# A recommender tower: output of 480 samples by VectorE's weighting and one matmul, the last 32 with samples on partitions and a store of their own

## The diff under test

The output of the first 480 samples: VectorE multiplies the second layer's output by the output weights and adds its two halves (`weighted`), and one matmul with a column of ones sums over the partitions. This matmul stands after the last contraction step instead of before it. The last chunk's Relu and its sum are done in two halves. The last 32 samples: in the second dense layer the samples' activations are the stationary operand, so the result has the samples on 32 partitions and the 256 outputs as columns; the bias comes in by a matmul with a row of ones ahead of it, and one VectorE instruction does Relu, the weighting and the sum to one number for each partition. The 480 outputs are stored from one partition as soon as they are copied, the last 32 by a store of their own from 32 partitions. Two more transfers at the start bring the bias and the output weights as rows, and four more memsets prepare the rows and the column of ones.

```diff
@@ -73,10 +73,11 @@
 DENSE = 16
 LATE = B - SB
 COLS = [(0, LATE), (LATE, B)]
-H1_AT, H2_AT, Y_AT, H1_DIRECT_AT = 4, 6, 8, 9
-
-
-def tower(nc, ids, table_starts, x_index, x_row, h_row, row_key, dense_t, table, w0a, w0b, w1, wt1, b1, wt2, b2, wt3, out):
+CUR1_PARTS = [(0, NC // 2), (NC // 2, NC)]
+H1_AT, H2_AT, Y_AT, H1_DIRECT_AT = 4, 6, 9, 9
+
+
+def tower(nc, ids, table_starts, x_index, x_row, h_row, row_key, dense_t, table, w0a, w0b, w1, wt1, b1, wt2, b2, wt3, b2_row, wt3_row, out):
     with ExitStack() as ctx:
         def sb(name, shape, dt=F32):
             return ctx.enter_context(nc.sbuf_tensor(name, shape, dt))
@@ -120,12 +121,22 @@
         zin_b = sb("zin_b", [P, B])
         h1_sb = sb("h1_sb", [P, M1, B])
         h2_sb = sb("h2_sb", [P, M2, B])
-        y_sb = sb("y_sb", [1, B])
+        y_sb = sb("y_sb", [1, LATE])
+
+
+        ones = sb("ones", [P, 1])
+        weighted = sb("weighted", [P, M2, LATE])
+        one_row = sb("one_row", [P, SB])
+        b2_row_sb = sb("b2_row_sb", [P, H2])
+        wt3_row_sb = sb("wt3_row_sb", [SB, H2])
+        late_sb = sb("late_sb", [SB, H2])
+        y_late = sb("y_late", [SB, 1])
 
         acc0 = [bank(f"acc0_{n}") for n in range(2)]
         acc1 = [bank(f"acc1_{n}") for n in range(2)]
         h1_ps = [bank(f"h1_ps{n}") for n in range(M1)]
         h2_ps = acc0
+        late_ps = acc0[0]
         y_ps = acc1[CH % 2]
         warm_ps = acc1[0]
         h0_ps = h1_ps
...
@@ -220,9 +236,11 @@
                         rows[:, first:first + D].rearrange("(j k) d -> j k d", k=TAIL_F),
                         e[TAIL_P:TAIL_END, c % ES, at:at + TAIL_F * D].rearrange("j (k d) -> j k d", d=D),
                     ).then_inc(x_stored[c % ES], 16)
-            sp.wait_ge(y_ready, len(COLS))
-            sp.dma_start(out, y_sb[:, :]).then_inc(stored, 16)
-            sp.wait_ge(stored, 16)
+            sp.wait_ge(y_ready, 1)
+            sp.dma_start(out[:, :LATE], y_sb[:, :]).then_inc(stored, 16)
+            sp.wait_ge(late_done, 1)
+            sp.dma_start(out[:, LATE:].rearrange("o b -> b o"), y_late[:, :]).then_inc(stored, 16)
+            sp.wait_ge(stored, 32)
 
         @block.gpsimd
         def _(pool):
@@ -307,23 +325,21 @@
                     if half:
                         ins.then_inc(h1_mm, 1)
 
-            def mlp_h2(part):
-                lo, hi = COLS[part]
+            def mlp_h2():
+                lo, hi = COLS[0]
                 for k in range(M1):
-                    pe.wait_ge(h1_ready, part * M1 + k + 1)
+                    pe.wait_ge(h1_ready, k + 1)
                     for m in range(M2):
                         ins = nc.tensor.matmul(h2_ps[m][:, lo:hi], wt2_sb[:, k, m * P:(m + 1) * P],
                                                h1_sb[:, k, lo:hi], start=(k == 0), stop=(k == M1 - 1))
                         if k == M1 - 1:
                             ins.then_inc(h2_mm, 1)
 
-            def mlp_y(part):
-                lo, hi = COLS[part]
-                for m in range(M2):
-                    pe.wait_ge(h2_ready, part * M2 + m + 1)
-                    ins = nc.tensor.matmul(y_ps[0:1, lo:hi], wt3_sb[:, m:m + 1], h2_sb[:, m, lo:hi],
-                                           start=(m == 0), stop=(m == M2 - 1))
-                ins.then_inc(y_mm, 1)
+            def mlp_y():
+                pe.wait_ge(row_zeroed, 2)
+                pe.wait_ge(weighted_ready, 1)
+                nc.tensor.matmul(y_ps[0:1, 0:LATE], ones[:, :], weighted[:, 1, :],
+                                 start=True, stop=True).then_inc(y_mm, 1)
 
             def pick(c):
                 pe.wait_ge(gathered[c], gathered_of(c))
@@ -367,18 +383,22 @@
                             mlp_h1(0, 1)
                         if k == H2_AT:
                             pe.wait_ge(h_ready, CH)
-                            mlp_h2(0)
+                            mlp_h2()
                         if k == Y_AT:
                             pe.wait_ge(cur1_ready, CH - 1)
-                            mlp_y(0)
+                            mlp_y()
                         if k == H1_DIRECT_AT:
                             pe.wait_ge(h1_ready, M1)
                             mlp_h1(1, 0)
+            pe.wait_ge(row_zeroed, 4)
+            pe.wait_ge(h2_ready, M2)
+            nc.tensor.matmul(late_ps[0:SB, 0:H2], one_row[:, :], b2_row_sb[:, :], start=True, stop=False)
             mlp_h1(1, 1)
-            pe.wait_ge(h2_ready, M2)
-            mlp_h2(1)
-            pe.wait_ge(y_ready, 1)
-            mlp_y(1)
+            for k in range(M1):
+                pe.wait_ge(h1_ready, M1 + k + 1)
+                ins = nc.tensor.matmul(late_ps[0:SB, 0:H2], h1_sb[:, k, LATE:], wt2_sb[:, k, :],
+                                       start=False, stop=(k == M1 - 1))
+            ins.then_inc(late_mm, 1)
 
         @block.scalar
         def _(act):
@@ -386,6 +406,7 @@
             act.dma_start(w0_ij[:, :, :], w0a).then_inc(w0_in, 16)
             act.dma_start(w0_ji[:, :, :], w0b).then_inc(w0_in, 16)
             act.wait_ge(zeroed, 3)
+            act.wait_ge(row_zeroed, 1)
             act.dma_start(wt1_a[0:DENSE, :], wt1[NF1 + L:, :]).then_inc(mlp_in, 16)
             act.dma_start(wt1_a[NF1:P, :], wt1[0:NF1, :]).then_inc(mlp_in, 16)
             act.dma_start(wt1_b[:, :], wt1[NF1:NF1 + L, :]).then_inc(mlp_in, 16)
@@ -394,6 +415,8 @@
             act.dma_start(wt3_sb[:, :], wt3).then_inc(mlp_in, 16)
             act.dma_start(b1_sb[:, :], b1).then_inc(mlp_in, 16)
             act.dma_start(b2_sb[:, :], b2).then_inc(mlp_in, 16)
+            act.dma_start(b2_row_sb[0:1, :], b2_row).then_inc(mlp_in, 16)
+            act.dma_start(wt3_row_sb[:, :], wt3_row.broadcast_to([SB, H2])).then_inc(mlp_in, 16)
 
             def take_h(c):
                 act.wait_ge(contracted, unit0(c, U0 - 1) + 1)
@@ -423,8 +446,9 @@
                 act.wait_ge(contracted, unit1(c, U1 - 1) + 1)
                 if c >= 2:
                     act.wait_ge(cur1_summed, c - 1)
-                nc.scalar.activation(cur1[:, c % 2, :], acc1[c % 2][:, :], ACT.Relu
-                                     ).then_inc(cur1_ready, 1)
+                for lo, hi in CUR1_PARTS if c == CH - 1 else [(0, NC)]:
+                    nc.scalar.activation(cur1[:, c % 2, lo:hi], acc1[c % 2][:, lo:hi], ACT.Relu
+                                         ).then_inc(cur1_ready, 1)
 
             def mlp(part):
                 lo, hi = COLS[part]
@@ -432,11 +456,13 @@
                     act.wait_ge(h1_mm, part * M1 + m + 1)
                     nc.scalar.activation(h1_sb[:, m, lo:hi], h1_ps[m][:, lo:hi], ACT.Relu,
                                          bias=b1_sb[:, m:m + 1]).then_inc(h1_ready, 1)
+                if part:
+                    return
                 for m in range(M2):
-                    act.wait_ge(h2_mm, part * M2 + m + 1)
+                    act.wait_ge(h2_mm, m + 1)
                     nc.scalar.activation(h2_sb[:, m, lo:hi], h2_ps[m][:, lo:hi], ACT.Relu,
                                          bias=b2_sb[:, m:m + 1]).then_inc(h2_ready, 1)
-                act.wait_ge(y_mm, part + 1)
+                act.wait_ge(y_mm, 1)
                 nc.scalar.activation(y_sb[:, lo:hi], y_ps[0:1, lo:hi], ACT.Copy).then_inc(y_ready, 1)
 
             def take_x(c):
@@ -504,14 +530,21 @@
                                         AX_X, ALU.add).then_inc(direct_summed, 1)
 
             def sum_cur1(c):
-                dve.wait_ge(cur1_ready, c + 1)
-                nc.vector.tensor_reduce(zin_b[:, c * SB:(c + 1) * SB],
-                                        cur1[:, c % 2, :].rearrange("p (b d) -> p b d", d=D),
-                                        AX_X, ALU.add).then_inc(cur1_summed, 1)
+                for n, (lo, hi) in enumerate(CUR1_PARTS if c == CH - 1 else [(0, NC)]):
+                    dve.wait_ge(cur1_ready, c + n + 1)
+                    ins = nc.vector.tensor_reduce(
+                        zin_b[:, c * SB + lo // D:c * SB + hi // D],
+                        cur1[:, c % 2, lo:hi].rearrange("p (b d) -> p b d", d=D), AX_X, ALU.add)
+                ins.then_inc(cur1_summed, 1)
 
             nc.vector.memset(zeros[:, :], 0.0).then_inc(zeroed, 1)
             nc.vector.memset(wt1_a[:, :], 0.0).then_inc(zeroed, 1)
             nc.vector.memset(zin_a[:, :], 0.0).then_inc(zeroed, 1)
+            nc.vector.memset(b2_row_sb[:, :], 0.0).then_inc(row_zeroed, 1)
+            nc.vector.memset(ones[:, :], 1.0).then_inc(row_zeroed, 1)
+            nc.vector.memset(one_row[:, :], 0.0).then_inc(row_zeroed, 1)
+            dve.wait_ge(row_zeroed, 3)
+            nc.vector.memset(one_row[0:1, :], 1.0).then_inc(row_zeroed, 1)
             dve.wait_ge(picks_in, 48)
             for n in range(PARTS):
                 nc.vector.tensor_scalar(pick_x[:, n, :, :], x_row_sb[:, :, :], key_sb[:, n:n + 1], None,
@@ -535,7 +568,16 @@
                         sum_direct(c)
                     if k == 3 and c > 0:
```

(21 more changed lines are left out.)

## The computation

```python
e = stack([tbl_f[ids[:, f]] for f in range(39)], axis=1)        # (512, 39, 16)
z0 = einsum('bid,bjd->bdij', e, e).reshape(512, 16, 39 * 39)
cur0 = relu(einsum('bdk,kl->bld', z0, W0))                      # (512, 128, 16)
next_h, direct0 = split(cur0, 2, axis=1)                        # 64 rows each
z1 = einsum('bid,bjd->bdij', e, next_h).reshape(512, 16, 39 * 64)
cur1 = relu(einsum('bdk,kl->bld', z1, W1))                      # (512, 128, 16)
z = sum(concatenate([direct0, cur1], axis=1), axis=-1)          # (512, 192)
h = concatenate([z, dense_ctx], axis=1)                         # (512, 208)
h = maximum(h @ W_top1 + b_top1, 0.0)                           # (512, 512)
h = maximum(h @ W_top2 + b_top2, 0.0)                           # (512, 256)
y = h @ W_top3                                                  # (512, 1)
```

## Baseline

| what | value |
|---|---|
| median of 3 runs | 443.27 us (441.71 to 444.27) |
| the profiled execution | 442.7 us, its span in the trace 440.9 us |
| granted TensorE clock, mean | 0.983 of full speed |
| TensorE matmul busy | 421.9 us (96% of the span) |
| VectorE busy | 298.3 us (68%) |
| ScalarE busy | 34.9 us (8%) |
| GpSimd busy | 251.6 us (57%) |
| chain that ended last | TensorE 81%, GpSimd 11%, DMA 3%, issue 3% |

### Profiler output for the unedited kernel

The page is one execution under the profiler, slowest core; times in us unless marked ns, Lnnn a source line. Parts: engine busy times, 40 slices in busy tenths (PEclk is TensorE's granted clock), DMA queues, the critical chain, the costliest instruction groups (busy, mean ns, idle before and its releaser), DMA issues.

```text
span 440.9 us, 2955 instructions
## 1 busy us (share of the span) xinstructions
PE 421.9 (96%) x1034; PEld 193.6 (44%) x1034; DVE 298.3 (68%) x280; ACT 34.9 (8%) x61; POOL 251.6 (57%) x203
## 2 busy tenths in 40 slices
PE   8799993699999999999999999999999999999997
PEld 3456441344444444444444444444444444444444
DVE  1245760788787787878787877778778787788310
ACT  1025000000000000000000000000000000000212
POOL 5777887888888887858884888588805000000000
PEclk9999998699999999999999999999999999999999
DMA  7400154350744282347314750575056504031000
GB/s 247 124 5 7 18 94 114 139 108 14 215 131 85 38 284 55 47 113 218 81 19 91 244 97 13 106 239 107 7 103 234 98 2 86 12 65 30 1 0 2
DMA packets 25010, 40.72 MB, mean 92 GB/s; under 512 B 6971, under 2 KB 11969, under 8 KB 24866
## 3 DMA queue, kind: packets, MB, share of 16 engines
q10 hardware_dynamic: 10320, 17.72, 19.8%
q0 software_dynamic: 10224, 19.69, 15.8%
q1 hardware_dynamic: 4450, 3.11, 2.5%
HBM read 23.65 MB, written 1.12 MB: 56 GB/s over the span
## 4 chain that ended last, share of the span: by engine, by line
PE 81%; POOL 11%; issue 3%; DMA 3%; DVE 0%; SPq 0%; ACT 0%; DVEq 0%; POOLq 0%
PE acc L294 57%; PE acc L282 20%; POOL e L237 11%; PE acc L315 2%; PE h_ps L305 2%; DMA x<-x_pair,index_sb 1%; DMA e<-table,rows_sb 1%; DMA starts_sb<-table_starts 1%; PE acc L324 0%; DMA x_pair<-e 0%; POOL x L248 0%; DVE prod L476 0%; SPq L214 0%; SPq L219 0%; POOL rows_sb L255 0%
## 5 line engine op out<-in xcount | busy, mean ns | idle before, releaser
L294 PE MATMUL acc<-prod,w_sb 128*128 128x512 f32 x640 | 277.9, 592 | 0.0
L495 DVE TENSOR_TENSOR prod<-x,h 128x1024 f32<-128x1024 f32 x160 | 194.3, 1224 | 61.1 <-PE acc L294 29.8
L237 POOL DMA_INDIRECT e<-table,rows_sb x162 | 206.4, 1274 | 49.3 <-issue 48.8
L294 PEld LDWEIGHTS acc<-prod,w_sb 128*128 128x128 f32 x640 | 121.6, 190 | 152.7 <-issue 152.7
L282 PE MATMUL acc<-prod,w_sum 128*128 128x512 f32 x224 | 100.9, 603 | 11.4 <-DVE prod L476 11.4
L476 DVE TENSOR_TENSOR prod<-x 128x1024 f32<-128x1024 f32 x48 | 58.6, 1226 | 44.4 <-PE acc L294 16.5
L282 PEld LDWEIGHTS acc<-prod,w_sum 128*128 128x128 f32 x224 | 43.2, 194 | 66.2 <-issue 66.2
L248 POOL DMA_INDIRECT x<-x_pair,index_sb x35 | 44.2, 1264 | 34.2 <-DVE prod L495 16.1
L407 ACT ACTIVATE h_direct<-acc 128x512 f32<-128x512 f32 x16 | 9.6, 597 | 177.7 <-PE acc L282 177.7
L426 ACT ACTIVATE cur<-acc 128x512 f32<-128x512 f32 x16 | 9.6, 597 | 172.7 <-PE acc L294 172.7
L508 DVE TENSOR_REDUCE zin_b<-cur 128x32 f32<-128x512 f32 x16 | 10.9, 679 | 14.6 <-ACT cur L426 14.6
(11 more groups left out here) (26 smaller groups left out, 43.1 us busy)
## 6 DMA issues: line engine op xcount, KB each, us to landing
h<-h_direct ACTq DMA_DIRECT2D x60, 256.0 KB, 5.9
e<-table,rows_sb POOLq DMA_INDIRECT x162, 3.2
w_sb<-w SPq DMA_DIRECT2D x1, 1280.0 KB, 11.5
x_pair<-e SPq DMA_DIRECT2D x42, 24.4 KB
x<-x_pair,index_sb POOLq DMA_INDIRECT x35, 5.6
wt_sb<-wt ACTq DMA_DIRECT2D x1, 512.0 KB, 9.6
w_ij<-w0a ACTq DMA_DIRECT2D x1, 448.0 KB, 4.0
w_ji<-w0b ACTq DMA_DIRECT2D x1, 448.0 KB, 7.6
```

Of the source, the lines that this page charges most:

```text
L237: pool.indirect_dma_start(out=e[:, c % ES, k * D:(k + 1) * D], out_offset=None, in_=table, in_offset=bass.IndirectOffsetOnAxis(ap=rows_sb[ ...
L294: ins = nc.tensor.matmul(acc1[c % 2][:, :], w1_sb[:, t, :], prod[:, u % RING, n, :], start=(t == 0), stop=(t == TILES1 - 1))
L495: nc.vector.tensor_tensor(prod[:, u % RING, :, :], x_at(c)[:, a, :].unsqueeze(1).broadcast_to([P, 2, NC]), h[:, c % 2, 2 * q:2 * q + 2, :] ...
```

## Forecast, written ahead of the run

TensorE was taken to have no idle time up to the last contraction, so only the last 10 us would change. Gains of 0.4 + 0.6 less 0.3 take 0.7 us off 443.27, giving 442.6 us, range 440.9 to 444.2.

## Measured

The edit hardly moved the run time (+0.37%).

| what | before | after |
|---|---|---|
| median | 442.71 us (10 runs, 441.18 to 444.27) | 444.85 us (10 runs, 443.24 to 445.97) |
| the profiled execution | 442.7 us | 444.18 us |
| its span in the trace | 440.9 us | 442.3 us |
| ratio of the times | | 1.0037, 95% interval 1.0019 to 1.0055 |

The changed kernel is slower: by the ratio 0.37%, about 1.6 us (0.8 to 2.4); the two medians lie 2.1 us apart. That is small, but the interval of the ratio does not reach 1. Yet in the trace the last store is issued *earlier* than before, at 438.07 us instead of 439.32.

The account below looks back on a forecast made before the run.

Parts of the forecast that it names:

- fourth term: Last store: 32 separate words from 32 partitions instead of one 2 KB row, allowed 0.3 us more.
- the other side: Last store: 32 single words land 1.5 us later than a row and take the gain back, 444.0 us.
- first term: Output row of the 480 samples, one matmul after the last contraction, Relu and reduction in halves: about 0.4 us gained.
- second term: Second layer of the last 32 samples, four products of 256 columns: 1.7 to 1.9 us in all, no gain.
- third term: Second layer's end to the last store: one VectorE pass replaces ScalarE, TensorE and ScalarE, 0.6 us gained.
- The start and the middle: Up to the last contraction: TensorE's work unchanged, new transfers and memsets run in gaps of waiting engines, no effect.
- three arithmetic terms: Tail work ahead of the last store: gains of 0.4 us, none and 0.6 us.

## Afterwards

### Why the prediction was wrong

The prediction was 442.6 us, slightly faster, range 440.9 to 444.2: 0.7 us taken off 443.27, the median of the first three runs of the kernel before. The measured median was 444.85 us, beside 442.71 for ten runs of the kernel before; the ratio says 0.37% slower (0.19% to 0.55%), about 1.6 us, the medians 2.1 us.

In what follows the tail of the kernel is counted from the start of one block of matmuls, the last contraction steps, which follow the second dense layer of the 480 samples; this block begins at 427.15 us before and at 426.92 us after. The wait is SyncE's wait for the landing, that is for the count that says that the stored data is in memory.

**The main cause.** The last 32 outputs are stored as 32 single words from 32 partitions to neighbouring addresses, and this store is the last thing that the kernel waits for. From the start of its issue to the end of the span the changed kernel takes 4.23 us where the row store of before takes 1.58: 2.65 us more. With that store alone made a row, and all else of the change kept, the kernel took 441.78 us against 443.11 of the kernel before (ratio 0.9970) and the wait for the landing fell from 3.5 to 0.8 us. With the two stores of the change alone put into the kernel before, it took 445.43 us (ratio 1.0059) and the wait rose from 0.9 to 3.1 us. Two more kernels tell what in the form costs: with the same 32 words from the same 32 partitions written 512 bytes apart in a scratch tensor the wait was 1.0 us, side by side in it 2.9 us (one execution each, on different chips). What happens in the memory or on the way to it when neighbouring words arrive one by one was not seen, and the cause of the delay stays open there. The packets all end before 440 us in the trace, the landing is known near 441.9.

**The step that failed** is the fourth term, the price of the new last store: "Before, one row of 2 KB, 1.6 us from issue to the end of the span ... I allow 0.3 us more. No row shows that price." The 1.6 us were right (1.58). The added 0.3 measured 2.65 us, nine times as much. The prediction said itself that no row shows it, and it lay where nothing can hide it: behind the last instruction. It was the right danger, since the sentence on the other side named it, but its price there was still too low: 1.5 us, for 444.0 us in all (the terms give 443.27 - 1.0 + 1.5, or 443.8), and the range ended at 444.2. With 2.65 in place of 0.3 the sum as forecast would have been 0.4 + 0.6 - 2.65, or 1.65 us slower. The traces show the end of the span 1.63 us later behind the block's start. Put on 442.71 that is 444.3; the remaining 0.5 us to the median of 444.85 is small beside the 3 us over which the runs of either kernel spread.

**The first term**, the single output matmul moved behind the last contraction, was right in kind: most of the 1.7 us is given back because ScalarE copies the row ahead of the last Relu. The forecast was 0.4 us, the traces show 0.72. From the block's start to the Relu are 6.55 us instead of 7.09, so it begins 0.54 earlier where 0.35 was forecast. The row was ready 6.06 us behind the block's start, where the forecast comes to 6.20, and ScalarE began the Relu 0.46 us after the start of the copy, though the copy shows 0.56 us of busy time. From the Relu's begin to the next matmul are 1.19 us instead of 1.37, 0.18 less where 0.05 was expected from halving.

**The second term**, no gain from the second layer with samples on partitions, was a loss of 0.29 us: from the start of the first layer's second half to the end of the second layer 2.94 us instead of 2.65. The eight records of 256 columns stand 1.86 us in the chain behind the first layer, within the 1.7 to 1.9 us that were forecast. But the short records of before stood there only 1.58 us (14 of the 16 in the chain), as the prediction's own row showed, so its figures already gave a loss of 0.1 to 0.3 us that it put at nothing.

**The third term**, one VectorE pass in place of ScalarE, TensorE and ScalarE, was right: 0.47 us from the end of the matmuls to the issue of the store (0.41 for the pass) instead of 1.06, a gain of 0.59 where 0.6 was forecast.

**The start and the middle** changed nothing that counts, as assumed: in the first 80 us the matmuls were busy for 64.10 us instead of 64.36, and the block began at 426.92 us instead of 427.15. The two added transfers were issued by ScalarE from 7.83 to 10.83 us and the memsets ran on VectorE from 2.49 to 2.96 us, after which VectorE waited 7.05 us for a transfer. In the six traces of the changed kernel with another last store the block began between 426.37 and 427.35 us.

The three arithmetic terms together were forecast at 1.0 us and measured 1.02. The errors of the first and second term (0.32 and -0.29) cancelled, which was luck.

The Trainium skill, DMA: Bandwidth & Descriptors, section "Anatomy of one DMA — SWDGE (gpsimd) path", says that a DMA's semaphore can't be updated before the last byte is confirmed in the target memory, and that this receipt makes up most of the fixed cost of about 2 us. That section is on transfers issued by GpSimd; the stores here are issued by SyncE. The traces agree in where the time lies, behind the last packet (from 439.05 to about 441.9 us in the changed kernel); they show 0.8 to 1.1 us of wait behind the issue for the rows and for the words apart, and 2.8 to 3.5 us for neighbouring words, which the fixed cost does not tell. The same page, section "Specifications", says that pieces under 512 bytes are done by read-modify-write; single words 512 bytes apart landed as fast (1.0 us) as rows of 512 bytes (1.1 us), so shortness alone cost nothing here.

### What to carry to other kernels

A small result that is stored last should leave from one partition as one row and not as neighbouring single words. Here turning 32 outputs into a row by a matmul with an identity and a copy cost 0.54 us on the path and saved 2.7 us of waiting, so the changed arithmetic with a row store comes out at 0.9982 of the kernel before (0.9963 to 1.0000) instead of 1.0037, at most a little faster than before. When a sum has a term behind the last instruction, look for its row, or measure it alone in the kernel before, or let its range go beyond the whole gain (here the gain was 1.0 us and the price 2.65): nothing that follows can hide it. The time of a store is read from the wait for its landing, not from its packets.

### What the runs showed that was not expected

- 32 single words to neighbouring addresses landed 2.8 to 3.5 us after their issue, on 16 engines and, with 31 words, on one; 32 single words 512 bytes apart in 1.0 us, and 32 rows of 512 bytes in 1.1 us (the times are SyncE's wait behind the issue, the numbers of engines are read from the packet counts). The slow landing came with neighbouring words, on 16 engines as on one.
- The recorded packets of the slow store are over long before its landing is known: in the changed kernel none stands in the trace behind 439.05 us, and SyncE waited until about 441.9 us, 2.8 us more. For the single words 512 bytes apart this was about 0.3 us (438.6 to 438.9).
- ScalarE began its next instruction 0.10 us before the shown end of the copy ahead of it.
- In one execution of the kernel before with the word store, the granted clock of TensorE fell from 1.00 (2.4 GHz) to 0.62 on average, most of it at 1.2 GHz, while it ran the short matmuls of the last 32 samples, from 438.5 to 441.5 us, and those matmuls took 1.1 us more of the chain. It had been at 1.00 up to 439.0 us, and from 435 to 438.5 us TensorE had been idle for 0.6 us. In the kernel before it fell too, between 439.5 and 440 us (0.77 on average), but there the last matmul was over at 439.08. The execution with the word store was 1.9 us later in its work, so its matmuls were still running. In the seven other traces it was at 1.00 from 430 to 440 us.
